# Alternating the output tiles of two images, with the BatchNorm power awaited a tile later

### What is the reference?

```python
xr = _gn(x).reshape(b, c, PH, fh, PW, fw).mean(axis=(3, 5))
qkv = jnp.einsum('bchw,oc->bohw', xr, w_qkv)
...
attn = jax.nn.softmax(jnp.einsum('bhld,bhmd->bhlm', q, k) * temperature, axis=-1)
out = jnp.einsum('bhlm,bhmd->bhld', attn, v)
...
out = jax.image.resize(out, (b, TD, h, w), method='bilinear')
out = jnp.einsum('bchw,oc->bohw', out, w_proj)
mean = out.mean(axis=(0, 2, 3), keepdims=True)
var = out.var(axis=(0, 2, 3), keepdims=True)
out = (out - mean) * jax.lax.rsqrt(var + EPS_BN)
out = out * bn_gamma[None, :, None, None] + bn_beta[None, :, None, None]
return x + out
```

### Which lines change?

The order of the output tiles becomes (image 1, tile t), (image 0, tile t), with t as before 2 to 7 and then 0 and 1. A column serves two tiles in a row, so one column is made during each even tile, for the next two. VectorE's part is split in two: the reductions stay in the even tile ahead of unit 1, and what needs the power moves to the odd tile after it, ahead of unit 1 there. The five early reloads now belong to the tiles 1, 3, 5, 7 and 9 of the order, where they belonged to the tiles 6 to 10; their times, conditions and sizes are as before. The products of later columns use bank 4 alone.

```diff
-ORDER = [(1, t) for t in range(KEPT_FROM, TILES)] + [(1, t) for t in range(KEPT_FROM)] \
-    + [(0, t) for t in range(KEPT_FROM, TILES)] + [(0, t) for t in range(KEPT_FROM)]
-TILE_OF = [t for _, t in ORDER[:TILES]]
-SLOT_OF = [((B - 1) * TILES + t) % STREAM for t in range(KEPT_FROM, TILES)] \
-    + list(range(STREAM, SLOTS))
+TILE_OF = list(range(KEPT_FROM, TILES)) + list(range(KEPT_FROM))
+ORDER = [(own, t) for t in TILE_OF for own in (1, 0)]
+KEPT = range(0, 2 * STREAM, 2)
+LATE = range(1, 2 * (SLOTS - STREAM), 2)
+AGAIN = range(SLOTS, len(ORDER))
+SLOT_OF = [i for t in range(KEPT_FROM, TILES)
+           for i in (((B - 1) * TILES + t) % STREAM, STREAM + t - KEPT_FROM)][:SLOTS]
...
-        def bn_group(i):
-            return [k for k in (2 * i + 1, 2 * i + 2) if k < TILES]
+        def next_column(i):
+            k = i // 2 + 1
+            return k if i % 2 == 0 and k < TILES else None
...
-            reload(STREAM)
+            reload(LATE[0])
             sp.wait_ge(qk_done, B * LC)
-            reload(STREAM + 1)
-            reload(STREAM + 2)
+            reload(LATE[1])
+            reload(LATE[2])
...
             for i in range(len(ORDER)):
-                k = i % TILES
-                if i < TILES:
+                k = i // 2
+                if i % 2 == 0:
                     act.wait_ge(bn_ready, k + 1)
...
-            def bn_columns(ks, banks):
+            def bn_variance(k, n):
+                dve.wait_ge(bn_product, k + 1)
...
+                dve.tensor_scalar(bn_var[:, k:k + 1], bn_var[:, k:k + 1], 0.0, EPS_BN, ALU.max, ALU.add)\
+                    .then_inc(bn_var_ready, 1)
+
+            def bn_scale_shift(k):
+                dve.wait_ge(bn_rstd_ready, k + 1)
+                dve.tensor_tensor(bn_scale[:, k:k + 1], bn_rstd[:, k:k + 1], gam[:, k:k + 1], ALU.mult)
+                dve.drain()
+                dve.tensor_tensor(bn_var[:, k:k + 1], bn_cols[:, k, 0:1], bn_scale[:, k:k + 1], ALU.mult)
+                dve.drain()
+                dve.tensor_tensor(bn_shift[:, k:k + 1], bet[:, k:k + 1], bn_var[:, k:k + 1], ALU.subtract)\
+                    .then_inc(bn_ready, 1)
...
                 for u in range(UNITS):
-                    if u == 1 and bn_group(i):
-                        bn_columns(bn_group(i), [4, 5])
+                    if u == 1 and next_column(i) is not None:
+                        bn_variance(next_column(i), 4)
+                    if u == 1 and i % 2 == 1 and next_column(i - 1) is not None:
+                        bn_scale_shift(next_column(i - 1))
                     dve.wait_ge(scaled, i * UNITS + u + 1)
...
-                    if u == 1 and bn_group(i):
+                    if u == 1 and next_column(i) is not None:
                         wait(pe, added, (i - 1) * UNITS + 3)
-                        bn_products(bn_group(i), [4, 5])
+                        bn_products(next_column(i), 4)
```

More of the change, by code:

```diff
@@ L236, in place_loads @@
             stage1 = len(range(s, B * TILES, STREAM)) if s < STREAM else 0
-            again = sum(SLOT_OF[j] == s for j in range(STREAM, i + 1))
+            again = sum(SLOT_OF[j] == s for j in (*LATE, *AGAIN) if j <= i)
             return 16 * (stage1 + again)
@@ L309, in _ @@
             sp.wait_ge(pooled_done, (B - 1) * TILES + LAST_PAIRED[-1] + 1)
-            reload(STREAM)
+            reload(LATE[0])
             sp.wait_ge(qk_done, B * LC)
-            reload(STREAM + 1)
-            reload(STREAM + 2)
+            reload(LATE[1])
+            reload(LATE[2])
             sp.wait_ge(squared, B * TILES)
             sp.wait_ge(scored, B * ROUNDS)
-            reload(STREAM + 3)
+            reload(LATE[3])
             sp.wait_ge(cov_done, B)
-            reload(STREAM + 4)
+            reload(LATE[4])
             def store_units(i):
@@ L444, in _, with bn_power @@
             normalise_chunk(b, 2)
[L446 to L451, removed]
+            def bn_power(k):
+                pool.wait_ge(bn_var_ready, k + 1)
+                pool.tensor_tensor(bn_rstd[:, k:k + 1], bn_var[:, k:k + 1], minus_half[:, k:k + 1], ALU.pow)\
+                    .then_inc(bn_rstd_ready, 1)
             def split_low(i):
@@ L463, in _ @@
             split_low(0)
-            bn_power([0])
+            bn_power(0)
             split_low(1)
             for i in range(len(ORDER)):
-                if bn_group(i):
-                    bn_power(bn_group(i))
+                if next_column(i) is not None:
+                    bn_power(next_column(i))
                 if i + 2 < len(ORDER):
@@ new lines, in bn_variance @@
+            def bn_variance(k, n):
+                dve.wait_ge(bn_product, k + 1)
+                dve.tensor_copy(bn_cols[:, k, :], bank(n)[:, P:P + EXTRA])
+                dve.tensor_tensor_reduce(
+                    out=bn_junk[:, 0, :].rearrange("p (k n) -> p k n", k=CC),
+                    in0=bank(n)[:, 0:2 * (P + EXTRA)].rearrange("p (k n) -> p k n", k=2)[:, :, 0:P],
+                    in1=wp_n[:, TILE_OF[k], :].rearrange("p (k n) -> p k n", k=CC),
+                    scale=1.0, scalar=0.0, op0=ALU.mult, op1=ALU.add,
+                    accum_out=bn_within[:, k:k + 1]).then_inc(bn_read, 1)
@@ L878, in bn_columns @@
                 dve.drain()
[L879 to L882, removed]
+                dve.tensor_tensor_reduce(
+                    out=bn_junk[:, 1, 0:B], in0=bn_cols[:, k, 1:], in1=bn_cols[:, k, 1:],
+                    scale=1.0, scalar=0.0, op0=ALU.mult, op1=ALU.add,
+                    accum_out=bn_between[:, k:k + 1])
@@ L883, in bn_columns @@
                 dve.drain()
-                dve.tensor_tensor(bn_var[:, cols], mean, bn_scale[:, cols], ALU.mult)
+                dve.tensor_tensor(bn_var[:, k:k + 1], bn_within[:, k:k + 1], bn_between[:, k:k + 1], ALU.add)
                 dve.drain()
-                dve.tensor_tensor(bn_shift[:, cols], bet[:, cols], bn_var[:, cols], ALU.subtract)\
-                    .then_inc(bn_ready, len(ks))
-            bn_columns([0], [7])
+                dve.tensor_scalar(bn_var[:, k:k + 1], bn_var[:, k:k + 1], 0.0, EPS_BN, ALU.max, ALU.add)\
+                    .then_inc(bn_var_ready, 1)
@@ L890, in _ @@
+            bn_variance(0, 7)
+            bn_scale_shift(0)
             for i in range(len(ORDER)):
@@ L1235, in project, with bn_products @@
                 last.then_inc(low_done, 1)
[L1237 to L1245, removed]
+            def bn_products(k, n):
+                o = TILE_OF[k]
+                for cc in range(CC):
+                    last = pe.matmul(bank(n)[:, cc * P:TD + EXTRA],
+                                     lhsT=wp_t[:, cc, o * P:(o + 1) * P], rhs=cov_rows[cc],
+                                     start=(cc == 0), stop=(cc == CC - 1), skip_group_check=True)
+                last.then_inc(bn_product, 1)
             project(0)
@@ L1250, in _ @@
             pe.wait_ge(cov_added, B)
-            bn_products([0], [7])
+            bn_products(0, 7)
             project(1)
@@ L1262, in _ @@
                     wait(pe, added, (i - 1) * UNITS + u + 1)
-                    if u == 2 and bn_group(i):
-                        pe.wait_ge(bn_read, bn_group(i)[-1] + 1)
+                    if u == 2 and next_column(i) is not None:
+                        pe.wait_ge(bn_read, next_column(i) + 1)
                     if u == 3 and i + 2 < len(ORDER):
```

### What does the profiler show before the change?

How to read it: one execution, slowest core, us unless ns; L and a number is a source line. 1 busy time by engine, 2 the same in 40 slices (tenths; PEclk the granted TensorE clock), 3 DMA queues, 4 the chain that set the end, 5 groups by cost and what they waited for, 6 DMA issues and landing times.

```text
span 1034.5 us, 11733 instructions; the slowest of 8 cores (1028.7 to 1034.5 us)
## 1 busy us (share of the span) xinstructions
PE 852.7 (82%) x3874; PEld 517.5 (50%) x3874; DVE 749.5 (72%) x827; ACT 787.3 (76%) x1058; POOL 652.0 (63%) x647
## 2 busy tenths in 40 slices
PE   0055889998999889998899989898989999999980
PEld 0023456555555555555555555555555656655540
DVE  2254778796878787888688878887877856587670
ACT  3365787998899798979798979897969744468870
POOL 5477777777777768687778777777776610333420
PEclk9996687888898799889888889888978999999995
DMA  9999999999999999999999999999999444489998
GB/s 281 335 340 337 338 334 340 342 336 336 341 340 345 341 340 342 339 335 344 341 342 344 342 341 340 331 343 341 341 345 332 151 132 194 163 288 321 353 351 312
DMA packets 25596, 329.43 MB, mean 318 GB/s; under 512 B 2624, under 2 KB 3648, under 8 KB 6080
## 3 DMA queue, kind: packets, MB, share of 16 engines
q1 hardware_dynamic: 25536, 328.69, 93.4%
HBM read 295.12 MB, written 33.55 MB: 318 GB/s over the span
## 4 chain that ended last, share of the span: by engine, by line
DMA 36%; PE 21%; DVE 17%; POOL 9%; issue 7%; ACT 4%; SPq 2%; POOLq 1%; DVEq 1%; ACTq 0%
DMA slots<-item 36%; DVE slots L631 9%; POOL slots L367 8%; PE ps L1270 6%; PE ps L929 4%; ACT slots L483 2%; PE ps L1231 2%; PE ps L1033 2%; SPq L288 2%; DVE neg_max L685 2%; DVE slots L898 1%; ACT slots L511 1%; PE ps L1009 1%; PE ps L982 1%; PE ps L997 1%
## 5 line engine op out<-in xcount | busy, mean ns | idle before, releaser
L483 ACT ACTIVATE slots<-slots 128x4096 uint8<-128x4096 f32 x128 | 476.2, 3730 | 63.1 <-DMA slots<-item 63.0
L367 POOL TENSOR_TENSOR slots<-slots 128x2048 f32<-128x2048 f32 x95 | 430.7, 4538 | 92.4 <-DMA slots<-item 80.3
L631 DVE TENSOR_REDUCE slots<-slots 128x256 f32<-128x2048 f32 (+1 forms) x128 | 361.5, 2827 | 38.9 <-POOL slots L367 38.9
L929 PE MATMUL ps<-slots 128*128 128x512 f32 x512 | 266.5, 657 | 2.9 <-POOL slots L409 2.9
L945 PE MATMUL ps<-slots 128*128 128x256 f32 x512 | 145.3, 421 | 5.5 <-POOL slots L409 5.5
L929 PEld LDWEIGHTS ps<-slots 128*128 128x128 f32 x512 | 98.8, 208 | 94.2 <-issue 93.5
L511 ACT ACTIVATE slots<-ps,neg_max 128x256 f32<-128x256 f32 x256 | 118.6, 488 | 22.9 <-DVE neg_max L685 11.7
L945 PEld LDWEIGHTS ps<-slots 128*128 128x128 f32 x512 | 102.1, 209 | 49.4 <-issue 32.9
L685 DVE TENSOR_REDUCE neg_max<-ps 128x4 f32<-128x1024 f32 x64 | 78.0, 1219 | 48.0 <-PE ps L982 47.7
L898 DVE TENSOR_TENSOR slots<-slots,ps 128x1024 f32<-128x1024 f32 x64 | 77.1, 1219 | 22.6 <-ACT ps L607 20.3
L982 PE MATMUL ps<-slots 32*128 32x256 f32 x512 | 78.2, 426 | 18.4 <-ACT slots L502 9.9
(11 more groups left out here) (100 smaller groups left out, 938.3 us busy)
## 6 DMA issues: line engine op xcount, KB each, us to landing
slots<-item SPq DMA_DIRECT2D x138, 2048.0 KB, 25.2
out<-slots SPq DMA_DIRECT2D x14, 2048.0 KB, 27.4
out<-slots SPq DMA_DIRECT2D x8, 512.0 KB, 15.7
slots<-w_qkv_t SPq DMA_DIRECT2D x1, 3072.0 KB, 33.5
wp_t<-w_proj_t SPq DMA_DIRECT2D x1, 1024.0 KB, 18.4
wp_n<-w_proj SPq DMA_DIRECT2D x1, 1024.0 KB, 20.8
con<-tables SPq DMA_DIRECT2D x1, 460.0 KB, 3.2
```

Source lines behind the costliest of these rows:

```text
L367: pool.tensor_tensor(paired_rows[m % 2].rearrange("p (a r w) -> p a r w", r=2, w=W), rows[:, :, 0:2, :], rows[:, :, 2:4, :], ALU.add)\
L483: act.activation(junk[:, n % 2, :], slots[:, s, :], ACT.Square, bias=slots[:, s, 0:1], scale=-1.0, accum_out=sumsq[:, b % 2, t:t + 1]).the ...
L631: dve.tensor_reduce(dst, src, AX.XY, ALU.add).then_inc(pooled_done, 1)
L929: last = pe.matmul(bank(lc), lhsT=pooled[:, t, lc * P:(lc + 1) * P], rhs=w_t[:, t, 0:2 * TD], start=(t == 0), stop=(t == TILES - 1), skip_ ...
```

### What were the times without the change?

| | us |
|---|---|
| time, median of 3 runs | 1038.1 (1035.2 to 1040.39) |
| the profiled execution's own time | 1036.31 |
| its span, slowest core | 1034.5 |
| spans of the eight cores | 1028.7 to 1034.5 |

### What did the forecast say?

Column work bounds the first output tiles, then full DMA engines at 351 GB/s set the end. Closing most of 6.0 us of transfer holes takes 4 to 5 us off: 1033.6 us, a gain of 4.5 us, range 1029.5 to 1038.5.

### What happened to the run time?

About level: a run takes 0.42% less time than it did.

The changed kernel takes 1033.62 us (median of 22 runs, 1030.47 to 1039.37) against 1037.92 us for the kernel before (22 runs beside them): a ratio of 0.9958, with a 95% interval of 0.9943 to 0.9972. That is 4.3 us less. The profiled execution took 1030.47 us, the shortest of the 22, with a span of 1028.7 us on its slowest core.

The account below looks back on a forecast made before the run.

Parts of the forecast that it names:

- the first three tiles fall from 9.4 to about 6.9 us: First output tiles: without VectorE's wait for the power and one of two columns, each saves some 2.5 us.
- the terms of tiles 1 and 2: Output stage: tile 1 ready about 4 us earlier and tile 2 about 5 us earlier.
- a column costs each later even tile about 1 us of TensorE: Later even tiles: an added column eats up to 4 us of the compute gain, off the path because stores queue there.
- the holes of 900 to 930 us, worth 6.0 us, close for the most part: Early output stage: 230, 322 and 290 GB/s against 351 leave out 6.0 us; closing most takes 4 to 5 us off.
- the reloads land long before their tiles: Output stage: the reloads keep their times and land long before their tiles; no size given.
- what the compute gains late does not reach the end: Later tiles: compute there lies off the path, since stores queue; only how early transfers fill counts.
- The way to the other side: Output transfers: mixed reads and writes at 290 GB/s for 60 us cost 10.4 us, about 1044 us; slower by over 0.5%: 0.12.

### Why was the prediction right, and where it was loose?

The main cause: the kernel ends when the DMA engines have moved 16 stores and the last reloads, and that is 28 to 30 us behind VectorE's last add. The change makes the first output tiles come faster, so those engines have work earlier. Counted from the first power -0.5 on GpSimd, which opens the output stage, they moved 11.41 MB instead of 10.20 MB from 5 to 45 us behind it, which is 3.4 us at 354 GB/s. The output stage is 3.4 us shorter by the same traces on the slowest core and 4.5 us by the median of the eight cores, and the measured time fell by 4.3 us, from 1037.92 to 1033.62 us (ratio 0.9958, 0.9943 to 0.9972). The forecast was 1033.6 us.

**Step: the first three tiles fall from 9.4 to about 6.9 us.** Right, a little too low. A tile of the changed kernel takes 7.2 us (14.33 us for two with one column). The last unit of tile 0 was issued for its store 2.7 us earlier, counted from the first power (10.05 us behind it instead of 12.70); tile 1 came 5.2 us earlier (16.95 instead of 22.13 us) and tile 2 7.2 us earlier (24.4 instead of 31.5 us). The forecast had 2.7, 4 and 5 us, so the terms of tiles 1 and 2 were sized too small.

**Step: a column costs each later even tile about 1 us of TensorE.** Oversized: two tiles take 14.33 us with a column and 2 x 6.89 = 13.78 us without, so 0.55 us. It was rightly put off the path.

**Step: the holes of 900 to 930 us, worth 6.0 us, close for the most part.** Loose. Counted in bytes as above, 3.4 us were won back. While reloads and stores ran together, from 910 to 960 us, the changed kernel moved 316 GB/s on average with the DMA engines full, so the 351 GB/s of stores alone was too high a mark for that stretch. And the first hole, before tile 1 is ready, is still there: 221 GB/s at a DMA share of 0.55. The 4.5 us forecast lies near the measured 4.3 us, but the step from holes to microseconds was cruder than that suggests, and tiles that came earlier than forecast made up for holes that closed less: so close a match is in part luck.

**Step: the reloads land long before their tiles.** Right: in the output stage of the changed kernel VectorE's adds waited 19.9 us in total for ScalarE and never for a reload.

**Step: what the compute gains late does not reach the end.** Right, and the strongest result. With 20.7 us of extra matmuls put into tile 12 of the changed kernel (the tiles are 0 to 15), the last add ended at 1016.6 us and the span at 1025.8 us. With the same matmuls in tile 1, the last add ended at 1016.5 us and the span at 1044.2 us. Late, the delay was taken up by the transfers that queue, but for 0 to 2 us; early, it cost 18.4 us more.

**Which half of the change does it.** The prediction gave both a share and did not part them. The new order with the old column work gave a ratio of 1.0007 (0.9987 to 1.0028), so alternating the images is no help in itself. The deferred power with the old order gave 0.9994 (0.9974 to 1.0014). One column in two tiles with the power awaited at once gave 0.9976 (0.9955 to 0.9998), and the old order with seven of eight columns left out 0.9951 (0.9932 to 0.9970).

In these four kernels the slowest cores had a granted TensorE clock of 0.81 in the first tiles, and other cores of the same executions had 1.00. The table counts from the first power to the last add and to the end of the span, in us, as the median of the cores at that clock, in one execution of each kernel. "Before" and "changed" are of other executions; three cores of "before" fell below 1.00 for a while.

| kernel | at 1.00: cores, last add, end | at 0.81: cores, last add, end |
|---|---|---|
| before | 8, 118.4, 146.3 | |
| order alone | 4, 118.5, 145.2 | 4, 122.6, 148.8 |
| deferred power alone | 4, 115.7, 142.0 | 4, 122.2, 147.5 |
| one column in two tiles, power at once | 4, 121.4, 142.7 | 4, 124.7, 144.0 |
| seven columns left out | 2, 108.9, 141.0 | 6, 117.0, 143.2 |
| changed | 8, 113.2, 141.7 | |

At 0.81 a tile with two columns is 9.6 us of TensorE alone, so deferring the power brings little (1.3 us against the order alone), and spreading the columns over more tiles, which the new order makes possible, brings 4.8 us. At 1.00 the deferral alone brings 3.2 us against the order alone, the spread columns alone 2.5 us, and both together 3.5 us, so the two remove much the same hole. The cores at one clock differ by 1 to 6 us within one execution, so steps of 1 us in this table are not shown.

**The way to the other side**, transfers held at 290 GB/s for 60 us: it did not come. From 45 to 105 us behind the first power the changed kernel moved 328 and 358 GB/s in two stretches of 30 us, against 320 and 361 before.

**The rate of the drain.** The 354 GB/s at which the queued stores drain agree with the Trainium skill, "HBM Reference", section "Specifications (TRN2)", which gives each of two cores that share a memory domain about 358 GB/s when both stream. By that rule there is little to be had in the queued part, and what can be moved is its start. The figure is no hard ceiling here: another core of the same execution moved 370 GB/s over 30 us, from 955.07 to 985.07 us.

### What carries over to other kernels?

When transfers end far behind the last instruction, find the last moment at which the DMA engines were idle: here the work ahead of it set the end, and 20.7 us of work behind it, against a queue of 29.7 us, cost 0 to 2 us. Setup that comes once per channel block is best spread so that the first outputs leave early, here by letting two outputs in a row share it. Before an expected gain is put on one engine's wait, add up the work of the next engine in the same tile, at the lowest clock that the traces show: on the cores at 0.81 the deferred power removed a wait that TensorE's own 9.6 us stood behind. And look at all cores of a trace and not at the slowest alone: on the cores at 1.00 the same change took some 3 us off the output stage.

### What did the runs show of the hardware?

**Small operations of VectorE waited for GpSimd.** Part of the old 5.0 us of column work in tile 0 was of this kind. VectorE, kernel before:

```profile
895.43 0.86 DVE L882 TENSOR_TENSOR bn<-bn,con 128x2 f32<-128x2 f32 x1 [0.89 <-POOL bn L450]
896.36 0.80 DVE L884 TENSOR_TENSOR bn<-bn_cols,bn 128x2 f32<-128x2 f32 x1
897.24 0.16 DVE L886 TENSOR_TENSOR bn<-con,bn 128x2 f32<-128x2 f32 x1
```

GpSimd in the same microseconds:

```profile
895.36 0.91 POOL L457 TENSOR_TENSOR con<-o_sb,a_t 128x384 f32<-128x384 f32 x1
896.23 0.92 POOL L458 TENSOR_TENSOR a_t<-o_sb,a_t 128x384 bf16<-128x384 f32 x1
```

Operations on two values a partition took 0.86 and 0.80 us beside GpSimd's and 0.16 us between them; each slow one ends with GpSimd's (896.29 against 896.27 us, and 897.16 against 897.15 us). In the changed kernel the same three stand where GpSimd is idle and take 0.15 to 0.16 us:

```profile
897.06 0.15 DVE L884 TENSOR_TENSOR bn<-bn,con 128x1 f32<-128x1 f32 x1
897.29 0.16 DVE L886 TENSOR_TENSOR bn<-bn_cols,bn 128x1 f32<-128x1 f32 x1
897.52 0.16 DVE L888 TENSOR_TENSOR bn<-con,bn 128x1 f32<-128x1 f32 x1
```

The Trainium skill, "SBUF — State Buffer", section "Who interferes with whom", says that an operation of VectorE with two inputs in SBUF contends with one of GpSimd that reads SBUF, and that the loser is blocked for the whole instruction. These rows agree. The power itself is what starts both engines at once, so waiting for it at once had a price beyond the wait.

**The clock in the first output tiles was not the same on all cores.** On the slowest core it was 1.00 in the traces of before, of the changed kernel and of the two delays, and 0.81 until 945 to 955 us in the other four. But in each of those four executions two to four of the eight cores had 1.00, and they were done before every core at 0.81. What TensorE did ahead does not tell the two apart: in the kernel with the order alone it was busy 10.00 of 10.00 us from 860 to 870 us on core 1, at 0.81, and 10.00 of 10.00 us from 870 to 880 us on core 2, at 1.00. The cause is not shown. 0.81 is neither of the engine's two levels (1.2 and 2.4 GHz): 24 upsampling matmuls took 5.18 us at 1.00 and 6.30 us at 0.81.

**A hole in TensorE's work can cost clock as well.** In the kernel before, three of the eight cores (0, 3 and 6) fell below 1.00 behind the hole of the first tiles. On core 0 TensorE was busy 2.92 of 5.00 us from 895 to 900 us at a clock of 0.74, had 0.92 in the next 5 us, and two powers were 10.6 us apart there instead of 9.4 us. In the changed kernel, without these holes, all eight cores had 1.00 in the same part.

**Full DMA engines did not mean one rate.** From 910 to 920 us the changed kernel moved 306 GB/s and from 920 to 930 us 299 GB/s. Then it went on so:

```profile
930.00:940.00 10.00, 9.86 (x56) 5.99 (x56) 8.07 (x14) 7.93 (x9) 3.32 (x5) 1.00 1.01 383
940.00:960.00 20.00, 19.86 (x107) 11.06 (x106) 14.97 (x25) 15.61 (x18) 8.64 (x10) 1.00 1.00 297
960.00:980.00 20.00, 19.86 (x110) 11.45 (x109) 14.96 (x28) 15.19 (x18) 8.69 (x11) 1.00 1.01 367
980.00:1000.00 20.00, 16.36 (x81) 7.85 (x79) 16.54 (x17) 15.50 (x15) 3.19 (x4) 1.00 1.01 348
```

At a DMA share of about 1 that is 297 to 383 GB/s from 910 to 960 us, while reloads and stores ran together, 316 GB/s on average. From 960 to 1000 us, with almost only stores left, it was 357 GB/s, and 354 GB/s in the 10 us behind that.
